# Expert blocks ordered by the chunk of their first row, results combined in pieces between the blocks, and the attention's spread opened with its upper half

### What is the reference?

```python
h = tok_ref(x, W, b, gamma, beta)                      # conv of 5 frames, relu, batch norm
h = h + attn_ref(layernorm(h), qkv_w, qkv_b, rpb, proj_w, proj_b)
h = h + ffn_ref(layernorm(h), Wg, bg, W1, b1, W2, b2)

# attn_ref: each token attends to 13 neighbours
attn = softmax(einsum('bhld,bhlkd->bhlk', q, k_win) + rpb[:, rpb_idx])
out  = einsum('bhlk,bhlkd->bhld', attn, v_win)         # then @ proj_w + proj_b

# ffn_ref: top 2 of 8 experts, weighted by their probabilities
probs = softmax(xf @ Wg + bg)
comb  = probs * mask_of_top_2(probs)
for e in range(8):
    out = out + comb[:, e:e + 1] * (gelu(xf @ W1[e] + b1[e]) @ W2[e] + b2[e])
```

### What does the change do?

The table now has one entry per expert and group of chunks (9 x 8 = 72) instead of one per expert: a block belongs to the group in which its first row falls, and the blocks are ordered by that. It is made by matmuls and column operations in place of row operations. So the results of chunk c are all there after block NEEDED[c]-1, and the fetches, the weighing by ScalarE (both results now), the additions by VectorE and the stores are placed between the blocks: one piece is one of a chunk's two results. Chunks 11 to 15 (LATE) are combined after the last block; there ScalarE weighs the first result and VectorE the second. The blocks' loop is written out, the results' staging buffers are four instead of two, and the spread of the attention opens its first two groups with the upper halves ahead of the wait for the lower half.

```diff
+NEEDED = [(TOP * CT * (GATED[GATE_OF[c]][-1] + 1) + NE * (BLK - 1)) // BLK for c in range(NC)]
+FETCH_AT = [n + 6 + c % 2 for c, n in enumerate(NEEDED)]
+STORE_AT = [FETCH_AT[c] + 5 + c % 2 for c in range(NC)]
+LATE = [c for c in range(NC) if STORE_AT[c] > NB + 2]
+SCALED_AT = {(c, j): FETCH_AT[c] - 1 + c % 2 + j for c in range(NC) if c not in LATE for j in range(TOP)}
+ADDED_AT = {cj: at + 1 for cj, at in SCALED_AT.items()}
...
         def over_blocks(engine, body):
-            (seven blocks written out, a Fori of eight blocks each, the rest written out)
+            for b in range(-3, NB + 3):
                 body(b, b % 8, lambda d: 0 <= b + d < NB)
...
-            for par in range(2):
-                sp.wait_ge(s_ysc[par], sent((NB - 1 - par) // 2 * 2 + par, par))
-            (then fetch and store, four chunks in flight)
+            def load_and_combine(b, u, inside):
+                load_block(b, u, inside)
+                for c in range(NC):
+                    if c not in LATE and STORE_AT[c] == b:
+                        store(c)
+                for c in range(NC):
+                    if FETCH_AT[c] == b:
+                        fetch(c)
+            over_blocks(nc.sync, load_and_combine)
+            (then the fetches that are left, and the stores of LATE)
...
             def spread(c, between):
+                def half(g, part, first):
+                    for j0, nj, b in ((0, JA, 4), (JA, JB, 5)):
+                        dst = bank[b + 2 * (g % 2)][:, 0:nj * JS].rearrange("p (j n) -> p j n", j=nj)[:, :, 0:SUB]
+                        ins = nc.tensor.matmul(dst, head_expand[:, ROWS[g], :], part[:, j0:j0 + nj, :],
+                                               start=first, stop=not first)
+                    return ins
                 pe.wait_ge(s_hi, c + 1)
+                for g in range(2):
+                    upper_half(g)
                 pe.wait_ge(s_sc, SMS * c + SMS)
                 for g in range(NG):
-                    (upper and lower half of both parts of the group)
+                    if g > 1:
+                        upper_half(g)
+                    half(g, p_lo, False).then_inc(s_px, 1)
                     between(g)
...
             pe.wait_ge(s_slot, SLS * len(GATED))
-            nc.tensor.matmul(bank[3][0:TT, 0:NE], ones16[:, :], counted[:, :], start=True, stop=True)
+            (the running counts of all groups, their running sum, and each block's expert, row and life, as matmuls)
...
+            def weigh_results(c, j):
+                act.wait_ge(s_comb[c % 4], 32 * (c // 4) + 32)
+                for t in range(TPC):
+                    part = comb[c % 4][:, j, C * t:C * t + C]
+                    i = c * TPC + t
+                    ins = nc.scalar.activation(part, part, ACT.Copy, scale=weight[:, j, i:i + 1])
+                ins.then_inc(s_first, 1)
...
+            def add_result(c, j):
+                rows = tile_rows(tokens, c)
+                dve.wait_ge(s_first, TOP * c + j + 1)
+                if j == 1:
+                    dve.wait_ge(s_sum, c + 1)
+                V.tensor_tensor(rows, rows, comb[c % 4][:, j, :].rearrange("p (t c) -> p t c", t=TPC), ALU.add
+                                ).then_inc((s_sum, s_acc)[j], 1)
...
-            (the tail's combination: one addition, and four multiply-and-adds of one tile)
+            for i, c in enumerate(LATE):
+                (second *= weight; rows += second; rows += first: three operations over all four tiles)
```

More of the change, by code:

```diff
@@ L68 @@
 GTILES = 2 * TPC
+NGR = len(GATED)
+SEGS = NGR * NE
+NEEDED = [(TOP * CT * (GATED[GATE_OF[c]][-1] + 1) + NE * (BLK - 1)) // BLK for c in range(NC)]
[4 more added lines that the diff above has]
+ADDED_AT = {cj: at + 1 for cj, at in SCALED_AT.items()}
+ROUND_UP = 2.0 ** 23
 def view(t, parts, offset, *dims, part0=0):
@@ L182, in tower @@
         chosen = sb("chosen", [TT, GTILES, NE], F16)
-        counted = sb("counted", [TT, NE], F16)
+        counted = sb("counted", [TT, NGR + 1, NE], F16)
         fresh = sb("fresh", [TT, NE], F16)
@@ L188, in tower @@
         tb_n = sb("tb_n", [TT, NE])
[L189 to L196, removed]
+        tb_id = sb("tb_id", [SEGS, NB])
+        tb_upto = sb("tb_upto", [SEGS, SEGS])
+        tb_expert = sb("tb_expert", [1, SEGS])
+        tb_m = sb("tb_m", [SEGS, 2])
+        tb_new = sb("tb_new", [SEGS, 1])
+        tb_end = sb("tb_end", [SEGS, 1])
+        tb_start = sb("tb_start", [SEGS, 1])
+        tb_vals = sb("tb_vals", [SEGS, 3])
+        tb_has = sb("tb_has", [SEGS, NB])
         tb_e = sb("tb_e", [1, NB])
-        tb_s = sb("tb_s", [1, NB])
         tb_u = sb("tb_u", [1, NB])
@@ L218, in tower @@
         act_lo = [view(chan, C, 2 * FB + i * FB + FB // 2, [1, FB // 2]).bitcast(F16) for i in range(2)]
-        ys = [view(pool_mem, 128, 4 * SPT * ROW + 2 * BLK + i * SPT * C, [C, SPT], [1, C]) for i in range(2)]
+        ys = [view(pool_mem, 128, 4 * SPT * ROW + 2 * BLK + i * SPT * C, [C, SPT], [1, C]) for i in range(2)] + \
+             [view(bias, 128, i * SPT * C, [C, SPT], [1, C]) for i in range(2)]
         comb = [view(qk[1], TT, NW // 2 + i * TOP * TPC * C, [TPC * C, TOP], [1, TPC * C]) for i in range(4)]
@@ L328, in tower @@
         s_ev = sem("s_ev")
-        s_ysc = [sem(f"s_ysc{i}") for i in range(2)]
+        s_ysc = [sem(f"s_ysc{i}") for i in range(4)]
         s_comb = [sem(f"s_comb{i}") for i in range(4)]
@@ L354, in over_blocks, with sent @@
         def over_blocks(engine, body):
-            def fixed(b):
+            for b in range(-3, NB + 3):
                 body(b, b % 8, lambda d: 0 <= b + d < NB)
[L358 to L370, removed]
+        def sent(b):
+            return 16 * SPT * (b // 4 + 1)
         def wait_alone(eng, semaphore, value):
@@ L409, in tower @@
         N_GCONST = 25
-        TABLE = 15
+        TABLE_NEW, TABLE_HAS, TABLE = 6, 12, 18
         RANKS = 320
@@ L521, in load_block, with fetch @@
                                  ).then_inc(s_xb[buf], 16)
-            over_blocks(nc.sync, load_block)
-            def fetch(c, u):
+            def fetch(c):
+                u, n = c % 4, min(NEEDED[c], NB)
+                for b in range(n - 4, n):
+                    sp.wait_ge(s_ysc[b % 4], sent(b))
+                wait(sp, s_acc, c - 3)
                 for j in range(TOP):
@@ L535, in store @@
                              tile_rows(tokens, c)).then_inc(s_out, 16)
-            for par in range(2):
-                sp.wait_ge(s_ysc[par], sent((NB - 1 - par) // 2 * 2 + par, par))
[L539 to L545, removed]
+            def load_and_combine(b, u, inside):
[7 more added lines that the diff above has]
+            over_blocks(nc.sync, load_and_combine)
+            for c in range(NC):
+                if FETCH_AT[c] > NB + 2:
+                    fetch(c)
+            for c in LATE:
                 store(c)
@@ L584, in _ @@
             G.memset(before[:, :], 1.0).then_inc(s_gconst, 1)
-            G.memset(counted[:, :], 0.0).then_inc(s_gconst, 1)
-            G.memset(tb_tri[:, :, :], 1.0).then_inc(s_gconst, 1)
+            G.memset(counted[:, :, :], 0.0).then_inc(s_gconst, 1)
+            G.memset(tb_upto[:, :], 1.0).then_inc(s_gconst, 1)
             G.memset(pad[:, :, :], 0.0).then_inc(s_gconst, 1)
@@ L602, in _ @@
                                pattern=[[1, TT]], channel_multiplier=-1).then_inc(s_gconst, 1)
-            pool.affine_select(out=tb_tri[:, :, :], in_=tb_tri[:, :, :], compare_op=ALU.is_ge, fill=0.0, base=0,
-                               pattern=[[1, NE], [-1, NE]], channel_multiplier=0).then_inc(s_gconst, 1)
+            pool.affine_select(out=tb_upto[:, :], in_=tb_upto[:, :], compare_op=ALU.is_ge, fill=0.0, base=0,
+                               pattern=[[1, SEGS]], channel_multiplier=-1).then_inc(s_gconst, 1)
             pool.wait_ge(s_gconst, N_GCONST)
@@ L678, in experts @@
                             out=results, out_offset=bass.IndirectOffsetOnAxis(ap=ids[(u - 2) % 4][:, k:k + 1], axis=0),
-                            in_=ys[u % 2][:, k, :], in_offset=None,
-                            bounds_check=TOP * NTOK - 1, oob_is_err=False).then_inc(s_ysc[u % 2], 16)
+                            in_=ys[(u - 2) % 4][:, k, :], in_offset=None,
+                            bounds_check=TOP * NTOK - 1, oob_is_err=False).then_inc(s_ysc[(u - 2) % 4], 16)
             over_blocks(nc.gpsimd, experts)
@@ L790, in spread, with upper_half @@
             def spread(c, between):
-                pe.wait_ge(s_hi, c + 1)
-                pe.wait_ge(s_sc, SMS * c + SMS)
-                for g in range(NG):
+                def half(g, part, first):
[4 more added lines that the diff above has]
+                    return ins
+                def upper_half(g):
                     wait(pe, s_pv, NG * c + g - 1)
@@ L796, in spread @@
                         wait(pe, s_res, c)
[L797 to L802, removed]
+                    half(g, p_hi, True)
```

(86 more changed lines are left out.)

2 lines of the change are left out of this document (1 added, 1 removed).

### What does the profiler show before the change?

How to read it: one execution, slowest core, us unless ns; L and a number is a source line. 1 busy time by engine, 2 the same in 40 slices (tenths; PEclk the granted TensorE clock), 3 DMA queues, 4 the chain that set the end, 5 groups by cost and what they waited for, 6 DMA issues and landing times.

```text
span 830.2 us, 17245 instructions
## 1 busy us (share of the span) xinstructions
PE 633.5 (76%) x5057; PEld 417.5 (50%) x5058; DVE 635.9 (77%) x1284; ACT 414.7 (50%) x924; POOL 539.1 (65%) x520
## 2 busy tenths in 40 slices
PE   7965568889888889888889873049999999999000
PEld 3543125546535555445555443027877878787000
DVE  4657578898988988988899784238888888888265
ACT  3467435434555344555432333037777777777243
POOL 6468514556967878886887877716777777777200
PEclk9987579999989999998999997569999999999655
DMA  6444100000000000000000151522333333331597
GB/s 188 130 137 152 52 0 1 1 1 3 25 26 27 24 14 17 26 27 26 20 17 17 48 217 39 129 72 80 94 89 87 86 90 93 81 91 36 130 263 205
DMA packets 79301, 59.43 MB, mean 72 GB/s; under 512 B 8638, under 2 KB 73767, under 8 KB 78736
## 3 DMA queue, kind: packets, MB, share of 16 engines
q1 hardware_dynamic: 66800, 41.15, 17.7%
q0 software_dynamic: 10848, 16.81, 6.9%
q10 hardware_dynamic: 1600, 0.81, 0.4%
HBM read 31.80 MB, written 28.30 MB: 72 GB/s over the span
## 4 chain that ended last, share of the span: by engine, by line
PE 45%; DVE 22%; issue 11%; POOL 7%; ACT 7%; SPq 5%; DMA 3%; DVEq 0%; POOLq 0%; ACTq 0%
DVE qk L1326 8%; PE banks L800 5%; DVE chan L1365 5%; PE banks L801 5%; POOL slots L635 4%; PE banks L784 3%; PE banks L917 3%; PE banks L933 3%; PE banks L931 3%; PE banks L918 3%; PE banks L919 3%; PE banks L935 3%; PE banks L755 2%; POOL results L677 2%; SPq L528 2%
## 5 line engine op out<-in xcount | busy, mean ns | idle before, releaser
L647 POOL TENSOR_TENSOR chan<-chan 128x504 f32<-128x504 f32 (+1 forms) x96 | 153.4, 1618 | 83.2 <-DVE chan L1365 80.6
L677 POOL DMA_INDIRECT results<-pool_mem,ids x147 | 154.6, 1052 | 77.2 <-issue 47.0
L1365 DVE TENSOR_TENSOR chan<-banks,v 128x819 f32<-128x819 f32 x128 | 125.9, 1007 | 34.5 <-PE banks L801 32.0
L800 PE MATMUL banks<-p_hi,head_expand 128*128 128x504 f16 (+1 forms) x256 | 96.9, 379 | 55.1 <-issue 47.4
L635 POOL DMA_INDIRECT slots<-xrow,idx x96 | 95.3, 992 | 29.3 <-issue 25.6
L1186 ACT ACTIVATE chan<-banks,cols 128x384 f32<-128x384 f32 x196 | 103.8, 581 | 18.7 <-PE banks L919 7.9
L1589 DVE SCALAR_TENSOR_TENSOR chan<-chan 128x384 f16<-128x384 f32 x196 | 105.2, 557 | 4.5 <-ACT chan L1193 1.0
L1326 DVE TENSOR_TENSOR qk<-banks,k 128x2772 f32<-128x2772 f32 x32 | 97.0, 3035 | 8.1 <-ACT q_copy L1089 8.1
L931 PE MATMUL banks<-qk,chan 128*128 x588 | 102.5, 219 | 0.9 <-DVE chan L1589 0.8
L933 PE MATMUL banks<-qk,chan 128*128 x588 | 102.2, 219 | 0.0
L935 PE MATMUL banks<-qk,chan 128*128 x588 | 102.0, 219 | 0.0
(11 more groups left out here) (217 smaller groups left out, 1418.9 us busy)
## 6 DMA issues: line engine op xcount, KB each, us to landing
pool_mem<-slots SPq DMA_DIRECT2D x49, 198.0 KB
qk<-results SPq DMA_DIRECT2D x32, 252.0 KB
pool_mem<-in_L_ffn_W_dram SPq DMA_DIRECT2D x16, 256.0 KB, 3.0
w_halves<-pool_mem SPq DMA_DIRECT2D x32, 128.0 KB, 2.1
out_dram<-tokens SPq DMA_DIRECT2D x16, 252.0 KB
qk<-in_x_dram SPq DMA_DIRECT2D x15, 256.0 KB, 3.2
qk<-w_halves SPq DMA_DIRECT2D x1, 3072.0 KB, 11.7
results<-pool_mem,ids POOLq DMA_INDIRECT x147
```

Of the source, the lines that this page charges most:

```text
L647: G.tensor_tensor(into, into, more, ALU.add).then_inc(s_add, 1)
L677: pool.indirect_dma_start(out=results, out_offset=bass.IndirectOffsetOnAxis(ap=ids[(u - 2) % 4][:, k:k + 1], axis=0), in_=ys[u % 2][:, k, ...
L800: nc.tensor.matmul(dst, lhsT, p_hi[:, j0:j0 + nj, :], start=True, stop=False)
L1365: V.tensor_tensor(view(pv, C, SUB * g, [CT, KS], [1, SUB]), by_key(4 + 2 * (g % 2)), view(v[par], C, LP * b + SUB * t, [1, KS], [1, SUB]), ...
```

### How fast was the old version?

| what | value |
|---|---|
| time, median of 3 | 831.29 us |
| the profiled execution's own time, and its span | 831.94 us, 830.2 us |
| TensorE (PE) busy, share of span | 633.5 us, 76% |
| VectorE (DVE) | 635.9 us, 77% |
| ScalarE (ACT) | 414.7 us, 50% |
| GpSimd (POOL) | 539.1 us, 65% |
| mean granted TensorE clock | 0.881 |

### Faster or slower?

The kernel now needs 7.1% less time.

The changed kernel takes 772.22 us (median of 4 runs, 771.4 to 773.7) against 832.09 us in the same comparison. The ratio is 0.9286, 95% interval 0.9254 to 0.9318: it is 60 us faster. The forecast was 780 us (764 to 799).

What follows compares the result with a forecast made beforehand. Transfers were taken to bound the tail, VectorE (with waits for the spread matmuls) the attention, and TensorE the expert blocks. 831.3 - 41 (tail) - 14 (attention) + 4 (blocks) = 780 us, 8 times in 10 between 764 and 799 us.

Steps and rivals of the forecast that it cites:

- the step on the attention: Attention: opening two groups early puts four of each chunk's matmuls into TensorE's idle time; 0.8 to 1 us per chunk, 14 us.
- the expert blocks' term: Expert blocks: 7 us charged for added pieces, 3 us given back for loop ends; 4 us added in the sum.
- The tail: After the last scatter: eleven chunks move under the expert blocks, about 12 us stay, 41 us removed.
- the loop ends: Expert blocks: the ends of the loop's turns fall away, giving back 3 us.
- The pieces' term: Expert blocks: a weighed piece costs ScalarE 1.3 to 1.6 us and VectorE 0.69 us; 7 us charged in all.
- the index tables: Before the expert blocks: the tables are still ready before the attention's last scatters end; no time charged.
- The way in which it might have failed: Expert blocks: added pieces starve TensorE, its clock halves for a quarter of 218 us; 54 us more, 834 us; slower 0.03.

### Why was the prediction right in its sum, and wrong in the step on the attention?

The main cause of the outcome (832.1 to 772.2 us) is that the combination of the results no longer follows the last block: from the last scatter's landing to the end it took 53.4 us and now takes 9.9 us. A second, smaller one is that TensorE no longer idles for 2.5 or 3.8 us at a stretch in most chunks of the attention: the first expert block starts 14.6 us sooner, and most of that is TensorE's clock. The expert blocks themselves took the same time (228.3 and 228.2 us). The kernel came out 8 us below the forecast of 780 us, and half of that is the expert blocks' term.

- The tail (fetching, weighing, adding and storing the results behind the last scatter), forecast at 12 us left and 41 us gained by moving eleven of sixteen chunks between the expert blocks: 9.9 us are left, 43.5 us gained. The mechanism held. With all chunks combined at the end in the changed kernel the tail was 37.8 us, and with the fetches also held back behind the last scatter 49.2 us. So 27.9 us come from placing eleven chunks between the blocks, and 11.4 us from the order of the blocks alone, through which a chunk's results are complete before the last block. The prediction didn't name this second part. The transfers set the pace of the long tails, as the prediction had it: the DMA engines were 85% busy in the tail of 53.4 us and 93% in that of 49.2 us.
- The expert blocks, forecast at 7 us lost for the added pieces (one piece is the weighing and adding of one of a chunk's two results, 22 in all) and 3 us won for the loop ends: 3.1 us lost (228.2 us against 225.1 us without the pieces) and 3.7 us won (228.3 us to 224.6 us in the kernel before with nothing but its loop written out). The pieces' term was mis-sized by a factor of two: 0.14 us per piece in place of 0.32. The prediction set ScalarE's four operations, 1.3 to 1.6 us, against the 1.05 us that this engine has to spare in one block. The trace shows 1.28 us for four, and over 100 us of the blocks ScalarE (93% busy) and VectorE (94%) still fit beside TensorE (99%). Expecting the loop ends to go and the index tables to be ready in time was right: the chain into the first block passes through the landing of the attention's last scatter (530.9 us) and a load, not through the table.
- The way in which it might have failed, a clock that falls in the blocks, didn't come: the granted clock stayed at 1.00 from 640 to 740 us, with TensorE busy for 99 of these 100 us.
- The attention, forecast at 14 us because spreading the upper float16 halves of two groups ahead of the wait for the lower half moves four matmuls of each chunk into TensorE's idle time: 14.6 us measured at the first expert block, but this is the step that failed. With the four early matmuls thrown away and made again behind the wait, so that nothing is moved, the kernel took 775.7 us; with them put back behind the wait and nothing in their place, 790.95 us; changed, 772.2 us. So 15.2 of 18.7 us are what TensorE's earlier activity does by itself. Before, it idled for 2.5 or 3.8 us in most chunks, and in about half of them the first matmuls after that started 0.42 us apart for 504 columns, which is 1.2 GHz; in one such chunk it was back at 0.22 us, 2.4 GHz, 4.8 us later, with VectorE waiting meanwhile. With early matmuls, of any use or none, the idle time falls into two pieces of 1.3 and 0.3 us, or 1.2 and 1.7 us. With them thrown away, the granted clock of the stretch from 160 to 460 us is 0.98 against 0.95 with the spread put back, and 5 chunks in place of 8 have half clock behind the wait. A chunk at half clock took 26.0 us and VectorE waited 2.9 us in it; at full clock it took 24.3 us with a wait of 1.3 us, both in the kernel before and with the matmuls thrown away. The Trainium skill (TensorE: Matmul & The Clock Gate, Part 1) puts it so: "the default state is throttled, and activity releases the throttle". By that rule even discarded matmuls gain time, and the run with them thrown away agrees.
- What the prediction had named as the cause, work moved out from behind the wait, is worth 0.64 us in a chunk of one kind (23.62 us against 24.26 us with the matmuls thrown away). In the other kind the changed kernel lost 0.95 us, as its matmuls behind the wait ran at half clock (24.18 us against 23.23 us). The net in time is 2.0 to 3.5 us, with intervals that overlap. The forecast of 0.8 to 1 us per chunk had no row behind it. That it came near the measured 1.1 us ((370.1 - 353.5) / 15) is luck.
- There is an end to it. With eight discarded matmuls per chunk added to the changed kernel the clock of the stretch was 1.00, and the time 774.7 us, not less: about half of the chunks lost their wait of 1.10 us, the other half got 0.95 us more of it, as the filling ran past the moment at which the real work was ready.
- Not separated: how much of the tail's last 4.2 us (53.4 to 49.2) the combination's new form is worth. The kernel before with its loop written out had 49.9 us with the old form. What decides between full and half clock after the same idle time isn't shown either: after 2.49 us of idling both occur. Also, the attention with the spread of before reached the first block at 548.5, 552.0 and 553.7 us in three kernels; sums that rest on these marks have that slack of some 5 us, the medians of time less.

### What carries over to other kernels?

Where a last phase only waits for everything before it, look first for an order of the work that completes its inputs in pieces: the order alone lets transfers start, and the arithmetic then fits into engines that the profile shows with slack, up to 94% busy beside a TensorE at 99%. When matmuls are moved into an idle gap, price the clock as well as the move, by the spacing of equal matmuls after the gap; a run in which the moved work is thrown away and done again in its old place tells the two apart. A filling that overruns a gap costs there what it wins elsewhere (0.95 us against 1.10 us here), so size it by the chunk in which the real work is ready soonest.

### What did the runs show of the hardware that was not expected?

- The granted clock reads as an average, and 0.95 against 0.98 looks small; but its low part lies where the chain passes. Three points over 300 us went with 12.7 us of a chain of 370. And the changed kernel, at 0.96, was the fastest of all: the average doesn't rank the kernels.
- The end of a loop's turn shows as 0.6 us and more between two of TensorE's blocks; written out, the 49 blocks with their five turns took 3.7 us less.
- The transfers in the blocks nearly doubled (DMA share 0.31 to 0.57), and GpSimd's scatters took 1.08 and 1.10 us each in place of 1.05 us. That the transfers did it isn't shown: with all chunks combined at the end (DMA share 0.39) they took 1.06 and 1.09 us, and in the kernel before with its loop written out (0.34) 1.07 us.
